# Grouping the ring writes of a relative-position attention by four tiles, with content scores twelve slots behind

**Profiler page.** How to read it: one execution, slowest core, us unless ns; L and a number is a source line. 1 busy time by engine, 2 the same in 40 slices (tenths; PEclk the granted TensorE clock), 3 DMA queues, 4 the chain that set the end, 5 groups by cost and what they waited for, 6 DMA issues and landing times. The chain is left out here.

```text
span 2763.8 us, 57100 instructions
## 1 busy us (share of the span) xinstructions
PE 2233.4 (81%) x20980; PEld 1808.0 (65%) x20980; DVE 1872.8 (68%) x3583; ACT 1606.7 (58%) x2307; POOL 500.3 (18%) x820
## 2 busy tenths in 40 slices
PE   7878887888887878778788778887867799797994
PEld 3556666666676666656666666666645577597993
DVE  5547777776776776766667777776778677664564
ACT  3356676666666666666666666666633466543551
POOL 1011111111111111111111111111101200157034
PEclk9968899888889898897888998898788899878997
DMA  7789999999999999998999999999840300114454
GB/s 272 271 296 336 334 351 333 319 324 308 334 325 325 329 335 316 325 327 310 316 327 328 335 335 334 318 336 320 315 148 0 156 1 0 38 57 157 132 172 132
DMA packets 233838, 713.55 MB, mean 258 GB/s; under 512 B 34427, under 2 KB 71791, under 8 KB 232559
## 3 DMA queue, kind: packets, MB, share of 16 engines
q1 hardware_dynamic: 207471, 649.25, 66.1%
q0 software_dynamic: 26112, 60.87, 8.1%
HBM read 345.61 MB, written 364.38 MB: 257 GB/s over the span
## 5 line engine op out<-in xcount | busy, mean ns | idle before, releaser
L587 DVE CUSTOM_DVE_ANT_0 sc<-pa,bd 128x1024 f32<-128x1024 f32 x512 | 626.6, 1224 | 455.3 <-issue 364.7
L547 ACT ACTIVATE sc<-sc,mn 128x1024 f32<-128x1024 f32 x512 | 588.5, 1150 | 393.3 <-DVE mn L587 388.1
L580 DVE COPY pt<-pp 128x512 f32<-128x512 f32 x1024 | 666.6, 685 | 100.4 <-PE pp L511 96.0
L554 ACT ACTIVATE ub<-pu 128x1152 f32<-128x1152 f32 x512 | 575.4, 1124 | 236.3 <-PE pu L469 234.4
L511 PE MATMUL pp<-ident_sb,sc 128*128 128x128 f32 x4096 | 668.5, 316 | 0.2 <-ACT sc L547 0.2
L469 PE MATMUL pu<-rp,qv 48*128 48x384 f32 (+2 forms) x1920 | 469.7, 367 | 234.1 <-DVE mn L587 216.1
L511 PEld LDWEIGHTS pp<-ident_sb,sc 128*128 128x128 f32 x4096 | 527.2, 161 | 122.0 <-issue 121.5
L469 PEld LDWEIGHTS pu<-rp,qv 48*128 48x128 f32 x1920 | 324.9, 211 | 261.7 <-issue 240.2
L530 PE MATMUL po<-pt,vh 128*32 128x128 f32 x8192 | 375.9, 308 | 143.0 <-DVE pt L580 136.3
L473 PE MATMUL pa<-kk,qu 48*128 48x512 f32 x1024 | 418.6, 492 | 0.0
L530 PEld LDWEIGHTS po<-pt,vh 128*32 128x32 f32 x8192 | 215.1, 119 | 288.9 <-DVE pt L580 261.7
(11 more groups left out here) (209 smaller groups left out, 2695.5 us busy)
## 6 DMA issues: line engine op xcount, KB each, us to landing
ring<-ub SPq DMA_DIRECT2D x512, 576.0 KB, 4.7
bd<-ring SPq DMA_DIRECT2D x512, 512.0 KB, 6.1
qsplit<-parts SPq DMA_DIRECT2D x48, 512.0 KB, 4.1
qv<-qsplit POOLq DMA_DIRECT2D x192, 64.0 KB, 3.9
kk<-qsplit POOLq DMA_DIRECT2D x192, 64.0 KB, 4.1
qu<-qsplit POOLq DMA_DIRECT2D x192, 64.0 KB, 6.2
xsort<-zeros SPq DMA_DIRECT2D x16, 624.0 KB, 6.9
sorted_x<-xsort SPq DMA_DIRECT2D x78, 128.0 KB, 2.6
```

What stands on the lines that cost most here:

```text
L547: nc.scalar.activation(sc[:, g % 4, :], sc[:, g % 4, :], ACT.Exp, scale=-1.0, bias=mn[:, g % 4:g % 4 + 1]).then_inc(s_exp, 1)
L554: nc.scalar.activation(ub[:, g % 4, :].rearrange("p (c n) -> p c n", c=3), pu[:, :, 0:UB], ACT.Copy).then_inc(s_ub, 1)
L580: nc.vector.tensor_copy(pt[:, g % 2, c * 512:(c + 1) * 512], pp[:, c, :]).then_inc(s_pt, 1)
L587: nc.vector.tensor_tensor_reduce(out=sc[:, g % 4, :], in0=pa[:, :], in1=bd[:, g % 4, :], scale=1.0, scalar=3e38, op0=ALU.add, op1=ALU.min, ...
```

**Old kernel.**

| What | Before |
|---|---|
| median of 3 runs | 2767.56 us |
| profiled execution, its own time | 2765.96 us |
| span of the profile | 2763.8 us |
| mean granted TensorE clock | 0.869 |
| TensorE / VectorE / ScalarE busy | 81% / 68% / 58% of the span |
| DMA, all queues | 233838 packets, 713.55 MB, mean 258 GB/s |
| of these under 512 B | 34427 packets |
| write to the ring, issue to landing | 4.7 us median, 512 issues of 576 KB |
| read from the ring, issue to landing | 6.1 us median, 512 issues of 512 KB |
| VectorE's sum (L587), idle ahead of it | 455.3 us, of which 364.7 us with no releaser shown |

**Task.**

```python
AC = jnp.einsum('bhid,bhjd->bhij', q + u_bias[None, :, None, :], k)
BD = jnp.einsum('bhid,hjd->bhij', q + v_bias[None, :, None, :], rp)
BD = _rel_shift(BD)
attn = jax.nn.softmax((AC + BD) * scale, axis=-1)
out = jnp.einsum('bhij,bhjd->bhid', attn, v)
```

**Patch.** The ring becomes four places of four tiles each, laid out so that a row of a place holds the row of all four tiles, 18 KB in one piece. `ub` holds two groups of four tiles instead of four tiles. One write carries a group of four tiles (2.36 MB); reads still take one tile each. A read is issued eight slots after its tile's position scores instead of three, and the content scores come twelve slots behind instead of five.

```diff
+        GT = 4
+        GROUPS = 4
-        ub = sb("ub", [P, 4, UW], fp32)
+        ub = sb("ub", [P, 2, GT, UW], fp32)
-        s_wr = [sem(f"s_wr{i}") for i in range(TPB)]
+        s_wr = [sem(f"s_wr{i}") for i in range(GROUPS)]
-        LAG = 5
-        READ = 3
+        LAG = 12
+        READ = 8
-                def write(g):
-                    sp.wait_ge(s_ub, g + 1)
-                    if g >= TPB:
-                        sp.wait_ge(s_rd[g % 4], (g - TPB) // 4 * 16 + 16)
-                    sp.dma_start(ring[g % TPB, :, :], ub[:, g % 4, :]).then_inc(s_wr[g % TPB], 16)
+                def write(q):
+                    sp.wait_ge(s_ub, (q + 1) * GT)
+                    if q >= GROUPS:
+                        for i in range(GT):
+                            sp.wait_ge(s_rd[i], (q - GROUPS + 1) * 16)
+                    sp.dma_start(ring[q % GROUPS, :, :, :], ub[:, q % 2, :, :]).then_inc(s_wr[q % GROUPS], 16)
                 def read(g):
-                    sp.wait_ge(s_wr[g % TPB], (g // TPB + 1) * 16)
+                    q = g // GT
+                    sp.wait_ge(s_wr[q % GROUPS], (q // GROUPS + 1) * 16)
                     if g >= 4:
                         sp.wait_ge(s_sc, g - 3)
-                    skew = ring[g % TPB, :, :].rearrange("p w -> (p w)")[P - 1:P - 1 + P * (UW - 1)]
-                    sp.dma_start(bd[:, g % 4, :],
-                                 skew.rearrange("(p w) -> p w", p=P)[:, 0:L]).then_inc(s_rd[g % 4], 16)
+                    pitch = GT * UW
+                    start = P - 1 + g % GT * UW
+                    skew = ring[q % GROUPS, :, :, :].rearrange("p t w -> (p t w)")[start:start + (P - 1) * (pitch - 1) + L]
+                    rows = bass.AP(skew.tensor, skew.offset, [[pitch - 1, P], [1, L]])
+                    sp.dma_start(bd[:, g % 4, :], rows).then_inc(s_rd[g % 4], 16)
                 for s in range(NG + READ):
-                    if valid(s):
-                        write(s)
+                    if valid(s) and s % GT == GT - 1:
+                        write(s // GT)
                     if valid(s - READ):
                         read(s - READ)
                 def keep_rows(g):
                     act.wait_ge(s_u, g + 1)
-                    if g >= 4:
-                        act.wait_ge(s_wr[(g - 4) % TPB], ((g - 4) // TPB + 1) * 16)
-                    nc.scalar.activation(ub[:, g % 4, :].rearrange("p (c n) -> p c n", c=3),
+                    q = g // GT
+                    if q >= 2:
+                        act.wait_ge(s_wr[(q - 2) % GROUPS], ((q - 2) // GROUPS + 1) * 16)
+                    nc.scalar.activation(ub[:, q % 2, g % GT, :].rearrange("p (c n) -> p c n", c=3),
                                          pu[:, :, 0:UB], ACT.Copy).then_inc(s_ub, 1)
-    d["ring"] = nc.dram_tensor("ring", (TPB, P, UW), fp32, kind="Internal").ap()
+    d["ring"] = nc.dram_tensor("ring", (4, P, 4, UW), fp32, kind="Internal").ap()
```

**Estimate beforehand.** The prediction took the ring's transfers in the attention to set the pace: a DMA share of about 0.98 saves 97 us, fewer completion packets about 20, fill and drain cost about 10, giving 2665 us, range 2590 to 2765.

**Effect.** Run time went up by 2.7%.

The changed kernel takes 2836.33 us (median of 4 runs, 2824.88 to 2856.57) against 2762.46 us: a ratio of 1.027, 95% interval 1.018 to 1.036. It is slower by 2.7%, not faster; whether by more than 2% the interval leaves open.

The account below looks back on a forecast made before the run.

Parts of the forecast that it names:

- That only the ring's path changes: Relative-position attention: the change was said to act only here, where ring transfers take 1885 us for 512 tiles.
- That a slot holds 3.42 us of transfer work, whatever the share: Attention slots: 0.93 x 3.68 = 3.42 us of transfer work, no byte taken away; at share 0.98, 3.49 us.
- That the transfers set the pace, and that more slack would fill them: Attention: transfers outlast some 2.6 us of compute a slot; reads issued four slots ahead save 0.19 us each, 97 us.
- That larger pieces bring little: Ring writes: larger pieces alone gain little, as stores of about 5 KB pieces already reach 405 GB/s.
- The rival, that large writes hold the queue and a stall comes once a group: Ring: each write holds the queue about 6 us, late reads stall engines, 128 us; slower wide-pitch reads; about 2800 us; slower 0.11.
- The small terms: Ring transfers and pipeline ends: about 20 us gained by fewer completion packets, about 10 us lost to longer fill and drain.
- fewer completion packets: Ring transfers: fewer completion packets may gain about 20 us.
- the longer fill and drain: Ends of the attention pipeline: costs about 10 us, as the last seven extra slots have reads alone at compute pace.

**Why the prediction was wrong.**

The prediction said 2665 us, 3.6% faster; measured were 2836.33 us, 2.7% slower. The main cause of the slowdown: writes grouped into one transfer with 18 KB pieces, at these lags, make the last loads of a burst land so late that TensorE waits 325.5 us for `qv`, the operand of the position scores, where before it waited 11.3 us. Issuing those loads ahead of the wait that stands in front of them, and changing nothing else, took the changed kernel from 2836 to 2601 us, and putting them first in the burst took it to 2620 us.

- **That only the ring's path changes: this step failed.** The prediction priced writes, reads and sums, and left out what else hangs on the distance between position scores and content scores. GpSimd's loads do: its queue waits for the content scores of one pair before it goes on to the next `qv`. With the content scores five slots back, that wait was over three slots before `qv` was due to be issued; with twelve it ends four slots after, and turns three loads at one time and six at another into nine in one burst. The diff does not touch that code. That the late issue alone is nearly harmless was shown by single-tile writes with the same lags and the same order of loads: 48 us of waiting, 2531 us.

- **That a slot holds 3.42 us of transfer work, whatever the share: this term of the sum was mis-sized.** The prediction divided 3.42 us by a share that it let rise from 0.93 to 0.98, for 3.49 us a slot. The share did rise, to 0.96, but a slot took 3.81 us, so it held about 3.66 us of busy time, for the same bytes, and the rate fell from 323 to 314 GB/s. The missing 0.32 us a slot are 164 us over 512 slots, nearly the whole error. A packet's time holds waiting as well as moving: by the packet records a 4.6 KB write took 201 ns on average before, with a median of 178.

- **That the transfers set the pace, and that more slack would fill them: right, but too small.** The prediction gave the slack 97 us. With the lags of twelve and eight alone and single-tile writes, the kernel took 2531 us against 2765 us of before, 234 us less, and moved 377 GB/s at a share of 1.01, against 323 at 0.93; VectorE's idle time ahead of its sum fell from 455.3 to 229.0 us. The slot took 3.17 us (164.2 to 1785.3 us over 511 slots) and its busy time fell to 3.20 us; a 4.6 KB write took 187 ns on average. That a read's landing had ended VectorE's waits before is not shown: the profile names the read for 37.9 of the 455.3 us and nothing for 364.7.

- **That larger pieces bring little: wrong in sign.** The prediction read from the 5 KB stores at 405 GB/s that writes could hardly go faster, which is so: an 18 KB piece took 691 ns (median) and a 4.6 KB piece 178, 26.7 and 25.9 bytes a ns. But it did not ask what the piece does to others. From single writes (2529 us, same ring layout) to four transfers issued together (2655 us) the bunching, with the two-group buffer of `ub` that belongs to it, cost 126 us; from those to one transfer with 18 KB pieces (2836 us), another 181 us. The `kk` loads landed in 5.2 us with the former and 8.0 us with the latter. The Trainium skill (DMA: Bandwidth & Descriptors, Queues, rings and completion order) says that an engine takes turns between its queues, a whole packet at a time. That a load waits longer behind larger pieces would fit it, though no row here shows the turns of one engine.

- **The rival, that large writes hold the queue and a stall comes once a group: near in its total by luck.** It gave about 2800 us and 2836 were measured. But it had 1 us a group, 128 us, of reads of the ring late for `bd`; the stall came every second group, at the start of a pair, at `qv`, and was 325.5 us. And it had slower reads at the wider pitch, which single writes into the wide ring showed to cost nothing (2529 against 2531 us).

- **What nobody priced: the clock.** After a wait for `qv` TensorE ran at a granted clock of 0.50 for some microseconds, always busy; once the DMA share then fell to 0.50, once it stayed at 1.00. With the waits gone the mean clock was 0.907, not 0.856, in the profiled executions, and the matmuls were busy for 2128.9 instead of 2235.6 us. What the clock alone cost was not measured. It does not explain the loss against the kernel before, whose matmuls were busy for 2233.4 us.

- **The small terms.** The prediction took 20 us for fewer completion packets; no run changes them alone. The records show some 6100 fewer 4-byte packets at about 9 ns each, which over 16 engines is an estimate of 3.5 us. It took 10 us for the longer fill and drain: with the lags alone the last sum began 35.0 us after the last write, before 13.2 us, which is 22 us more. And its own terms, taken from 2765.96 us, come to 2659 us and not to 2665.

Two things stay open. Why engines that are fully busy move only about 200 GB/s while loads and ring reads are under way together isn't settled. By the packet records of 200 to 2000 us in the changed kernel, a 4 KB read took 294 ns (median) in microseconds in which a load's packet began, and 159 ns in the others, while with single writes and the same lags it was 159 ns in both. That the loads and reads then have no writes between them fits the changed kernel: 298 ns in such microseconds without a write's packet, 159 ns in those with one. It does not fit the kernel before, where reads beside loads without a write took 159 ns. The other open thing is the 95 us that grouping still costs with `qv` in time. The engines were then as busy as with single writes (shares of 1.01 and 1.02) but moved 362 instead of 377 GB/s, 4% less, which is the size of the loss; why, no run shows.

**What to carry to other kernels.**

When the lag of a software pipeline changes, list every queue whose program order contains a wait on the moved stage, also those that the diff leaves alone: a wait that was over early can become the gate for whatever is issued behind it. Issue what is needed first ahead of such a wait, or at least first in its burst; here that was worth 235 and 216 us. Deeper lag and larger transfers are two changes, to be timed apart: the first was worth 234 us here, the second lost 307 us (2529 to 2836 us), of which 95 us stay when the delayed small loads are issued in time, and the net hid both. And a busy share is no measure of progress: a forecast that divides a fixed amount of work by it has to ask whether the work stays fixed.

**What the runs showed of the hardware.**

- Busy DMA engines are not moving engines: at a share of 1.03 they moved 186 GB/s, and 414 GB/s at 1.00 in the 10 us after that. Rate and share have to be read together.
- Pieces of 4.6 KB are nearly as good as pieces of 18 KB for a write (25.9 against 26.7 bytes a ns an engine).
- Small transfers, several in flight, kept the engines moving: with writes and reads of 0.6 and 0.5 MB, and loads of 64 KB among them, 377 GB/s over a millisecond; with writes of 2.36 MB, 314 GB/s, and 362 with the `qv` loads issued early. The Trainium skill (DMA: Bandwidth & Descriptors, Bandwidth, Measured) gives 341 GB/s for a transfer of 1 MB, loaded by GpSimd, and advises such sizes. That is one transfer's rate and not a stream's, and the advice did not carry over: here the larger writes made the stream slower.
- A row pitch of 18 KB instead of 4.6 KB, with a skew of four bytes a row, left the time of the ring's transfers as it was (2529 against 2531 us).
